# Normalisation, time mixing and the next normalisation as one stage, and two memsets fewer in the local layers

### What is the reference?

```python
h = _layernorm(x, axis=-1) * (1 + ca) + sa
x = x + ga * _L1_attn_ref(h, ...)          # the time mixing below
h = _layernorm(x, axis=-1) * (1 + cb) + sb
x = x + gb * _L1_ffn_ref(h, ...)           # two local attention layers, each with an MLP

# _L1_attn_ref
d = jnp.exp(-jnp.exp(time_decay))
new_state = xt + state * d                 # a scan over the tokens; prev is the state before the token
v_in = x * time_mix_v + prev * (1.0 - time_mix_v)
r_in = x * time_mix_r + prev * (1.0 - time_mix_r)
v = jnp.einsum('bsh,oh->bso', v_in, Wv)
r = jax.nn.sigmoid(jnp.einsum('bsh,oh->bso', r_in, Wr))
out = r * jnp.einsum('bsh,oh->bso', v, Wo)
```

### Which lines change?

The three stages become one, `mix_stage`, with one set of semaphores. The first normalisation gives out the reciprocal deviation block by block (logarithm, then exponential), the scan is split in two of 512 tokens with the second starting from the state of the first, and the mixing of block 0 stands ahead of the scan of block 1 in the order of VectorE. Three of the four parts of the selection of `XS` are cut finer; its first two copies stand between the updates of the two blocks. The normalisation of `XS` follows without a stage boundary, and its zeroing of the front of `YL` stands before the scaling of block 1. The loads ahead for the next stages are issued at the start of the joint stage. In the local layers the memsets of `kt` and `v` and the waits on them go.

```diff
@@ local layers (window_stage), GpSimd; PE, ACT and DVE lose their wait on s_ini
-                pool.memset(kt[:, :, :, :], 0.0).then_inc(s_ini, 1)
-                pool.memset(v[:, :, :], 0.0).then_inc(s_ini, 1)
-                pool.wait_ge(s_ini, 2)
@@ mixing_stage -> mix_stage, PE
+                for c in two:
+                    for k in range(DK):
+                        ins = pe.matmul(p_mean[c][:, :], g["ones"][:, :], X[:, k, tok(c)], start=(k == 0), stop=(k == DK - 1))
+                    ins.then_inc(s_mean, 1)
...
+                for c in two:
+                    pe.wait_ge(s_ve, 2 * c)
+                    pe.wait_ge(s_in, 4 * c + 2)
+                    for m in range(DK):
+                        for k in range(DK):
+                            ins = pe.matmul(p_v[m][:, :], wv[:, k, m * P:(m + 1) * P], inp[:, 0, k, tok(c)], start=(k == 0), stop=(k == DK - 1))
+                        ins.then_inc(s_v, 1)
+                    pe.wait_ge(s_xc, 2 * DK)
+                    pe.wait_ge(s_re, 2 * c)
+                    pe.wait_ge(s_in, 4 * c + 4)
...
+                pe.wait_ge(s_ve, 4)
+                for i in two:
+                    pe.wait_ge(s_own, 4 + i)
+                    for k in range(DK):
+                        ins = pe.matmul(p_v[i][:, 0:HB], g["ones"][:, :], XS[:, k, own(i)], start=(k == 0), stop=(k == DK - 1))
+                    ins.then_inc(s_mean3, 1)
@@ mix_stage, ACT
+                for c in two:
+                    act.wait_ge(s_var, c + 1)
+                    act.activation(lv[c][:, :], p_var[c][:, :], ACT.Ln, bias=g["bias"][:, 0:1]).then_inc(s_ln, 1)
+                    act.wait_ge(s_ln, c + 1)
+                    act.activation(rs[c][:, :], lv[c][:, :], ACT.Exp, scale=-0.5).then_inc(s_rs, 1)
...
+                decayed(0)
+                values_of(0)
+                decayed(1)
+                gates_of(0)
+                values_of(1)
+                gates_of(1)
+                act.preload_act_table_set(LN_EXP)
@@ mix_stage, DVE
-                dve.tensor_scalar(XS[:, :, :], X[:, :, later:later + BACK + OWN], half[:, 1:2], None, ALU.mult).then_inc(s_own, 1)
-                dve.wait_ge(s_own, 1)
-                dve.scalar_tensor_tensor(XS[:, :, BACK + PAD:], X[:, :, 0:LAST], half[:, 0:1], XS[:, :, BACK + PAD:], ALU.mult,
-                                         ALU.add).then_inc(s_own, 1)
+                for k in range(DK):
+                    scaled(0, k)
+                modulated(0)
+                scanned(0)
+                scaled(1, 0)
+                mixed(0, 0)
+                scaled(1, 1)
+                mixed(0, 1)
+                modulated(1)
+                scanned(1)
+                mixed(1, 0)
+                mixed(1, 1)
+                updated(0)
                 dve.wait_ge(s_load, 16 * len(ahead))
-                dve.wait_ge(s_x, 4)
+                dve.wait_ge(s_x, DK)
+                dve.tensor_scalar(XS[:, :, 0:front], X[:, :, later:later + front], half[:, 1:2], None, ALU.mult).then_inc(s_own, 1)
+                dve.tensor_scalar(XS[:, :, front:front + NB], X[:, :, 0:NB], half[:, 0:1], None, ALU.mult).then_inc(s_own, 1)
+                updated(1)
+                dve.wait_ge(s_x, 2 * DK)
+                dve.tensor_scalar(XS[:, :, front + NB:], X[:, :, NB:LAST], half[:, 0:1], None, ALU.mult).then_inc(s_own, 1)
+                dve.wait_ge(s_own, 3)
+                chosen(front, HB)
+                chosen(HB, BACK + OWN)
@@ build
-        norm_stage(nc, g, d, "n2", 1, 0, g["X"], own_y, T, NB)
-        mixing_stage(nc, g, d, local_loads[0] + mlp_loads[0])
-        norm_stage(nc, g, d, "n3", 1, 1, g["XS"], g["YL"], BACK + OWN, (BACK + OWN) // 2, front=True)
+        mix_stage(nc, g, d, local_loads[0] + mlp_loads[0])
```

More of the change, by code:

```diff
@@ L1355, in window_stage @@
         p_s = [s.ps(f"p_s{e}") for e in range(2)]
-        names = "ini gx pq pk pv qe ke ve sc mx ex rs pr tr tea teb o oe wo out ss ro sq x1 n rn a rt ad ahead".split()
-        (s_ini, s_gx, s_pq, s_pk, s_pv, s_qe, s_ke, s_ve, s_sc, s_mx, s_ex, s_rs, s_pr, s_tr, s_tea, s_teb,
+        names = "gx pq pk pv qe ke ve sc mx ex rs pr tr tea teb o oe wo out ss ro sq x1 n rn a rt ad ahead".split()
+        (s_gx, s_pq, s_pk, s_pv, s_qe, s_ke, s_ve, s_sc, s_mx, s_ex, s_rs, s_pr, s_tr, s_tea, s_teb,
          s_o, s_oe, s_wo, s_out, s_ss, s_ro, s_sq, s_x1, s_n, s_rn, s_a, s_rt, s_ad,
@@ L1433, in _ @@
             def _(pe):
-                pe.wait_ge(s_ini, 2)
                 def project_q(i):
@@ L1576, in _ @@
                 act.preload_act_table_set(EXP)
-                act.wait_ge(s_ini, 2)
                 def square(i, x):
@@ L1648, in _ @@
             def _(dve):
-                dve.wait_ge(s_ini, 2)
                 def norms(i, x):
@@ L1990, in _, with mix_stage, tok, ytok @@
                             n += 1
-def mixing_stage(nc, g, d, ahead):
+def mix_stage(nc, g, d, ahead):
     with ExitStack() as ctx:
         s = Scope(nc, ctx, "mx")
+        two = range(2)
+        HB = (BACK + OWN) // 2
         wv, wr, wo, pv = (g["mx_" + n] for n in ("wv", "wr", "wo", "pv"))
         dd, om = s.sb("dd", [P, DK]), s.sb("om", [P, 2, DK])
+        xc, sq = ([s.sb(f"{n}{i}", [P, DK, NB]) for i in two] for n in ("xc", "sq"))
+        lv, rs = ([s.sb(f"{n}{i}", [P, NB]) for i in two] for n in ("lv", "rs"))
         st = s.sb("st", [P, DK, TP])
-        tv = s.sb("tv", [P, 2, DK, T])
         inp = s.sb("inp", [P, 2, DK, T])
[L2004 to L2012, removed]
+        vv, rr, oo = (s.sb(n, [P, DK, NB]) for n in ("vv", "rr", "oo"))
+        p_mean, p_var, p_v = ([s.ps(f"{n}{i}") for i in two] for n in ("p_mean", "p_var", "p_v"))
+        p_r, p_w = p_mean, p_var
+        names = "load ini om d mean xc sq var ln rs xr y scan t in v ve r re w oo x own mean3 xc3 sq3 var3 ln3 rs3 xr3 y3 half".split()
+        (s_load, s_ini, s_om, s_d, s_mean, s_xc, s_sq, s_var, s_ln, s_rs, s_xr, s_y, s_scan, s_t, s_in, s_v, s_ve, s_r, s_re, s_w, s_oo,
+         s_x, s_own, s_mean3, s_xc3, s_sq3, s_var3, s_ln3, s_rs3, s_xr3, s_y3, s_half) = (s.sem(x) for x in names)
+        X, Y, XS, YL, half = (g[n] for n in ("X", "Y", "XS", "YL", "half"))
+        M = g["MOD"][:, 1, 0, :]
+        inputs = [(n, k) for n in two for k in range(DK)]
+        later = OWN_START[1] - BACK
+        front = BACK + PAD
+        def tok(c):
+            return slice(c * NB, (c + 1) * NB)
+        def ytok(c):
+            return slice(1 + c * NB, 1 + (c + 1) * NB)
+        def own(i):
+            return slice(i * HB, (i + 1) * HB)
         with nc.Block() as block:
@@ L2030, in _ @@
             def _(pe):
[L2031 to L2050, removed]
@@ new lines, in _ @@
+                for c in two:
[3 more added lines that the diff above has]
+                for c in two:
+                    pe.wait_ge(s_sq, c + 1)
+                    for k in range(DK):
+                        ins = pe.matmul(p_var[c][:, :], g["ones"][:, :], sq[c][:, k, :], start=(k == 0), stop=(k == DK - 1))
+                    ins.then_inc(s_var, 1)
@@ new lines, in _ @@
+                for c in two:
[8 more added lines that the diff above has]
+                    pe.wait_ge(s_in, 4 * c + 4)
+                    for m in range(DK):
+                        for k in range(DK):
+                            ins = pe.matmul(p_r[m][:, :], wr[:, k, m * P:(m + 1) * P], inp[:, 1, k, tok(c)], start=(k == 0), stop=(k == DK - 1))
+                        ins.then_inc(s_r, 1)
+                    pe.wait_ge(s_ln, 2)
+                    pe.wait_ge(s_ve, 2 * c + 2)
+                    pe.wait_ge(s_oo, 2 * c)
+                    for m in range(DK):
+                        for k in range(DK):
+                            ins = pe.matmul(p_w[m][:, :], wo[:, k, m * P:(m + 1) * P], vv[:, k, :], start=(k == 0), stop=(k == DK - 1))
+                        ins.then_inc(s_w, 1)
@@ new lines, in _ @@
+                pe.wait_ge(s_ve, 4)
+                for i in two:
+                    pe.wait_ge(s_own, 4 + i)
+                    for k in range(DK):
+                        ins = pe.matmul(p_v[i][:, 0:HB], g["ones"][:, :], XS[:, k, own(i)], start=(k == 0), stop=(k == DK - 1))
+                    ins.then_inc(s_mean3, 1)
+                pe.wait_ge(s_re, 4)
+                for i in two:
+                    pe.wait_ge(s_sq3, i + 1)
+                    for k in range(DK):
+                        ins = pe.matmul(p_r[i][:, 0:HB], g["ones"][:, :], sq[i][:, k, 0:HB], start=(k == 0), stop=(k == DK - 1))
+                    ins.then_inc(s_var3, 1)
@@ L2056, in _ @@
                 act.activation(dd[:, :], dd[:, :], ACT.Exp, scale=-1.0).then_inc(s_d, 1)
-                act.wait_ge(s_om, 1)
[L2058 to L2071, removed]
+                for c in two:
+                    act.wait_ge(s_xc, DK * (c + 1))
+                    act.activation(sq[c][:, :, :], xc[c][:, :, :], ACT.Square).then_inc(s_sq, 1)
@@ new lines, in _, with decayed @@
+                for c in two:
```

(99 more changed lines are left out.)

### Where does the old version spend its time?

One profiled execution on the slowest core, in us unless ns is written; L12 is line 12 of the kernel. 1 busy time (PEld: TensorE's weight loads), 2 busy tenths in 40 slices (PEclk: granted clock), 3 DMA queues, 4 the chain that ended last, 5 costly groups with the idle time before them and its releaser, 6 DMA issues. The chain is left out here.

```text
span 917.6 us, 12107 instructions; the slowest of 8 cores (911.5 to 917.6 us)
## 1 busy us (share of the span) xinstructions
PE 743.5 (81%) x4160; PEld 457.6 (50%) x4160; DVE 445.2 (49%) x1127; ACT 389.7 (42%) x849; POOL 104.1 (11%) x139
## 2 busy tenths in 40 slices
PE   5866999989659888779878375799976978999497
PEld 2412343433138777655444133466654754666386
DVE  3749778821435455640482633366642214466322
ACT  2510656666533334211332322666743317566331
POOL 1060000010000000000000001423210023232000
PEclk9965899999988998879999697999998979799887
DMA  8460920000400000010000532300000000000000
GB/s 219 165 140 15 178 76 13 8 10 11 138 1 1 1 2 1 1 48 0 1 1 0 170 106 78 117 1 2 1 1 0 1 1 0 1 1 2 1 0 24
DMA packets 25068, 35.24 MB, mean 38 GB/s; under 512 B 5304, under 2 KB 16056, under 8 KB 24880
## 3 DMA queue, kind: packets, MB, share of 16 engines
q1 hardware_dynamic: 25008, 34.47, 14.0%
HBM read 28.18 MB, written 3.70 MB: 35 GB/s over the span
## 5 line engine op out<-in xcount | busy, mean ns | idle before, releaser
L815 ACT ACTIVATE ca_pt<-ca_p_s 128x512 f32<-128x512 f32 (+3 forms) x192 | 79.7, 497 | 76.6 <-PE ca_p_s L689 65.3
L652 PE MATMUL ca_p<-ca_ks,ca_qs 96*128 96x512 bf16 (+3 forms) x152 | 51.3, 363 | 21.0 <-PEq L96 11.1
L833 DVE CUSTOM_DVE_ANT_0 g_Y<-ca_p,g_mqk 128x256 f32<-128x256 f32 (+3 forms) x98 | 45.6, 491 | 23.3 <-PE ca_p L652 13.9
L686 PE MATMUL ca_p_s<-ca_qs,ca_ks 99*128 99x512 bf16 (+3 forms) x192 | 51.4, 336 | 2.4 <-DMA ca_qs<-ca_mt 2.1
L1606 ACT ACTIVATE lo_pr<-lo_p_s,lo_nm 128x256 f32<-128x256 f32 (+1 forms) x80 | 35.9, 459 | 36.4 <-DVE lo_nm L1674 36.2
L652 PEld LDWEIGHTS ca_p<-ca_ks,ca_qs 96*128 96x128 bf16 x152 | 14.5, 101 | 62.9 <-DVE ca_mp L833 22.1
L698 PE MATMUL ca_p_o<-ca_pt,ca_vg 128*32 128x512 f32 (+3 forms) x384 | 41.7, 506 | 0.2
L1674 DVE TENSOR_REDUCE lo_nm<-lo_p_s 128x2 f32<-128x512 f32 (+1 forms) x40 | 24.7, 658 | 32.4 <-PE lo_p_s L1487 32.4
L1441 PE MATMUL lo_p_q<-lo_gx,g_lo_wq 128*128 128x128 f32 x176 | 28.8, 332 | 13.9 <-POOL lo_gx L1417 13.9
L836 DVE TENSOR_REDUCE ca_mp<-ca_p 128x1 f32<-128x512 f32 x54 | 35.2, 681 | 6.2 <-PE ca_p L652 5.8
L1423 POOL TENSOR_TENSOR lo_ta<-lo_xe,g_tab 128x512 f32<-128x512 f32 x22 | 27.9, 1269 | 76.2 <-ACT lo_xe L1587 74.9
(11 more groups left out here) (355 smaller groups left out, 1661.9 us busy)
## 6 DMA issues: line engine op xcount, KB each, us to landing
g_ml_w<-in_mlp_w_dram SPq DMA_DIRECT2D x2, 1536.0 KB, 14.6
ca_qs<-part_dram SPq DMA_DIRECT2D x18, 128.0 KB, 5.3
ca_ks<-part_dram SPq DMA_DIRECT2D x18, 128.0 KB, 7.3
g_wmod<-in_wmod_dram SPq DMA_DIRECT2D x1, 1536.0 KB, 12.9
part_dram<-sp_part SPq DMA_DIRECT2D x6, 256.0 KB, 2.9
part_dram<-g_part SPq DMA_DIRECT2D x6, 256.0 KB, 3.0
g_tab<-in_tab_dram SPq DMA_DIRECT2D x1, 1536.0 KB, 11.0
g_ml_w<-in_mlp_w_dram SPq DMA_DIRECT2D x2, 768.0 KB, 15.0
```

The lines of the kernel that those rows point to most:

```text
L652: pe.matmul(bank[:, 0:c1 - c0], qs[r][0:R0, j, t * P:(t + 1) * P], ks[r][0:R0, j, c0:c1], start=True, stop=True).then_inc(s_s1, 1)
L686: ins = pe.matmul(p_s[j][:, c0:512], ks[u][0:R0 + 3, j, kt * P:(kt + 1) * P], qs[u][0:R0 + 3, j, n * 512 + c0:(n + 1) * 512], start=True, ...
L815: act.activation(pt[:, st % 2, j, c0:512], p_s[j][:, c0:512], ACT.Exp).then_inc(s_ex, 1)
L833: ins = dve.tensor_tensor_reduce(kept[:, n % 2, 0:c1 - c0], bank[:, 0:c1 - c0], mqk[:, 512 - (c1 - c0):512], 1.0, -3.0e38, ALU.add, ALU.ma ...
```

### How fast was the old version?

| what | before |
|---|---|
| median of 3 runs | 923.79 us (920.93 to 923.82) |
| the profiled execution | 919.66 us; span of its slowest core 917.6 us |
| share of the span busy: PE, DVE, ACT, POOL | 81%, 49%, 42%, 11% |
| normalisation before the mixing | 497.7 to 512.1 us of the span |
| mixing stage | 512.9 to 548.2 us |
| normalisation after the mixing | 549.0 to 563.3 us |
| PE busy, granted clock: 497 to 513 us | 7.38 of 16 us, 0.88 |
| 513 to 524 us | 3.26 of 11 us, 0.50 |
| 524 to 549 us | 20.25 of 25 us, 0.91 |
| 549 to 566 us | 8.02 of 17 us, 0.70 |

### Did it help?

Change in run time: -2.6%.

| | kernel before | kernel after | ratio (95% interval) |
|---|---|---|---|
| first comparison, medians | 922.91 us | 899.18 us | 0.9741 (0.9720 to 0.9762) |
| second comparison, another profile of each, medians | 917.82 us | 898.39 us | 0.9791 (0.9775 to 0.9807) |

The change saves 23.7 us (2.6% of 922.9) by the medians of the first comparison (23.9 us by its ratio) and 19.4 us (2.1% of 917.8) by those of the second; 906.5 us had been forecast, with 902.5 to 911 as the range. In some runs the cores of one die show a lower clock and the time is longer (one of the four of the kernel after took 916.8 us, two of thirteen of the kernel before 997 and 1000, two of the four with the joint stage alone 989 and 990), and the ratios and their intervals leave such runs out.

A forecast was written before the change was run, and what follows sets the result against it. It took the joint stage as a chain through DVE, ACT and PE with no engine full, PE setting the pace from the first product. Stage 13.5 plus memsets 3.8 gave 17.3 off 923.8: 906.5 us, 902.5 to 911 in 8 of 10 cases.

The forecast's parts named there:

- the last term of its sum: Ahead of the first window in both local layers: two memsets of 0.95 us gone, 1.9 us each layer, 3.8 together.
- The chain to the first product: Start of the joint stage, up to the first mixing product: PE starts near 512.5 instead of 520.74, about 8 us earlier.
- take what they took: Mixing products of the joint stage: the clock has still fallen, so their time stays, about 3.4 us each; no saving.
- The tail: Last update to stage end: 2.5 us at the start, about 1.3 on the mean at full clock, 1.5 from the exponential.
- The clock behind the change: Local layers after the joint stage: no term in the sum; a lower clock there was named only as a risk.
- The feared way to the other side: Local layers: denser work lowers the clock from about 0.9 by a twentieth, adding 15 to 19 us, for 925 us.
- the sum of 17.3: Whole kernel: 13.5 us from the joint stage and 3.8 from the memsets, taken off 923.8 us.

The follow-up runs named there:

- the joint stage alone: The kernel after with the two memsets and the waits on them put back in the local layers: 904.7 and 905.3 us, beside 917.7 before.

### Why was the prediction wrong in size and right in direction?

The main cause of the measured outcome is the joint stage: it took 50.4 us where its three parts had taken 65.5 (65.4 on the same core). Of those 15.1 us, 8.1 are the earlier first mixing product (14.9 instead of 23.0 us after the start), 1.1 the products at the better clock, and 5.9 the shorter way from the last update to the end. With the joint stage alone the kernel took 904.7 and 905.3 us instead of 917.7. The rest comes with the memsets and lies in and around the local layers: with the memsets also out, 898.4.

The step of the prediction that failed is the last term of its sum: the memsets at a fixed 3.8 us, with TensorE's clock behind the stage held as it was. In its place the runs showed 6.6 us for the memsets on top of the joint stage (905.0 to 898.4) and nothing for them without it. That is 2.8 us, partly made up elsewhere; the larger part of the miss, about 5 us, is the level of the kernel before from which the sum was taken off, told at the end.

- **The chain to the first product was right.** The prediction added up the chain to the first mixing product, with an exponential that follows its own logarithm, the scaling, half a scan and two mixed inputs to 8 us; measured, 8.1. Durations of the kernel before were enough for it: no engine was full there, and VectorE did the same operations in another order.
- **The products "take what they took": wrong by 1.1 us.** The prediction left the products' time as it was, at the low clock. The first eight matmuls took 5.23 us instead of 6.35 (6.23 on the same core). TensorE had been idle for 6.76 us instead of 14.84, and the clock stood at 0.50 for 6.9 us around them instead of 17.1. The Trainium skill, "TensorE: Matmul & The Clock Gate", Part 1, says that the slow clock is the resting state and that activity releases it; the traces agree, as the stretches at 0.50 looked at here follow or hold a wait of TensorE (14.84 and 6.76 us at the first product, 1.5 us and shorter ones in the first local layer).
- **The tail was right in mechanism and short in size.** Said of the way from the last update to the end of the stage: 2.5 us at the start, 1.3 on the mean at full clock, 1.5 from the exponential that no longer waits for the other block, 5.3 together. Measured: the last update to the mean 0.9 instead of 3.3 us (2.3 saved), and from the mean to the end of the stage 10.7 instead of 14.2 (3.6 saved, against 2.8). On one core the mean gave its 1.3 us (4.90 to 3.62), and what stood behind it 2.2: the scaling began 2.75 us after the first matmul of the variance instead of 4.73, and what follows it took 4.3 instead of 4.6. With only the tail as before, the way from the last update to the first window was 5.3 us longer.
- **The memsets: the term of 3.8 us was the step that failed.** The prediction took the duration of the two memsets, 1.9 us ahead of each of the two local layers, as what the kernel gains. The wait is 1.8 us shorter ahead of each layer, but that isn't what the kernel gains. Both pairs out of the kernel before saved nothing (917.61 against 917.71 us), because the first local layer took 128.7 us instead of 123.6 at a clock of 0.91 instead of 0.97 (and the first MLP stood at 0.87 instead of 0.93), which ate the two shorter waits and the 2.9 us that the second layer gained. Out of the second layer alone they saved 5.4 us (912.45 against 917.82). On top of the joint stage they were worth some 6.6 us (905.0 to 898.4); on core 3 that is 1.8 and 1.8 us of waits, 1.7 in the first layer (125.6 to 123.9) and 2.0 in the second (115.2 to 113.2), 7.3 together, and the slowest core got less. So a term that was taken as a constant depends on what the kernel has ahead of it. The traces show the stretches at half clock move; what decides where they fall stays open.
- **The clock behind the change was held constant, and this is the same error at large.** The sum had no term for it. In the kernel after, the first layer kept its time (123.9 against 123.6) and the second took 113.2 us instead of 116.2, at 0.92 instead of 0.90. With two levels, twice the missing share of the clock times the length is the time at half clock: the second layer had 23 us of it and then 18. The Trainium skill, "TensorE: Matmul & The Clock Gate", Terms, prices throttled time by one less the share of the clock that is left. By that rule of the Trainium skill those 5 us are an estimate of 2.6 us; 3.0 were measured, which agrees. For the first layer with both memset pairs out it gives an estimate of about 8 us, and 5.1 were measured.
- **The feared way to the other side did not come.** The prediction priced a lower clock in the local layers, by a twentieth, at 925 us. With the whole change the clock moved up in the second layer and stayed in the first. With the joint stage alone it did fall in the first, from 0.97 to 0.95, and cost 2.0 us there.
- **Some 4 us of the first comparison did not come again.** In the first profile of the kernel before, cores 0, 1, 6 and 7 stood at 0.81 for 35 to 37 us of the last MLP, and it took 55.4 to 56.9 us there and 51.0 to 51.4 on the other cores. A second profile of the same kernel had none of it, and the second comparison gave 19.4 us instead of 23.7 with nearly the same time after (899.2, 898.4). That this stretch made the whole difference between 922.9 and 917.8 is not shown, as the timed runs of the first comparison have no traces; the one profiled run took 919.7, and that of the kernel after, whose slowest core lost some 4 us at 0.81 in the joint stage, 899.9.

Against 917.8 us the sum of 17.3 would have given 900.5; measured, 898.4. The miss of 7.3 us is thus about 2 us of size and about 5 us of another level. The 2 us are a difference of larger parts: on one core the stage gave 14.9 instead of 13.5 and the second layer 3.0 that no term held, while in both profiles of the kernel after the slowest core, whose clock differs from that of most others, gave some of it back. The level: the forecast stood on 923.8 us before, 6.0 more than 917.8, and the time after differed by 0.8 between the comparisons. The stage and the second layer are shown by the traces, while the share of the level is argued from two medians.

### What carries over to other kernels?

A chain that restarts at a stage boundary is priced well by adding up durations of the kernel before, if no engine is full; here 8 us were forecast and 8.1 measured. A wait of TensorE is not worth its length: with 1.8 us less ahead of both layers the kernel gained 0, and with 1.9 less ahead of the second alone 5.4 us, as the stretches at half clock moved behind them, so an edit in front of a long stage with short waits has to be measured with everything else in place, and one found worthless alone may pay in company. A comparison should be repeated with the kernel before on another occasion, and the per-core clock of both profiled runs read, before the last half per cent is explained.

### What did the runs show of the hardware?

- Where the half-clock stretches fall is nearly fixed by the program. In the kernel before, two profiles of eight cores each gave 123.6 to 123.7 us for the first layer and 116.2 for the second on all sixteen; with both memset pairs out, all eight cores had 128.7 to 128.8. It is not always fixed: with the memsets out of the second layer only, four cores took 113.0 us for it and four 107.4, with the same program and the same times up to it. In two profiles of the kernel after, thirteen of sixteen cores had 123.6 to 124.1 us for the first layer, the others 124.8 to 126.0.
- The second layer is able to run in 107.3 us (clock 0.98, some 4 us at half clock) instead of 116.2: four cores did with the memsets out of it only, and one core in a profile of the kernel after. Nothing here says how to get that on every core.
- There is a third level. The Trainium skill, "TensorE: Matmul & The Clock Gate", Part 1, tells of a peak-current limit at 13/16 of the clock that takes a whole die when several of its cores run dense matmuls. The level agrees (0.81); the extent does not: in the kernel before, cores 0 and 1 stood at it in the last MLP, and cores 2 and 3 of the same die stood at 0.99 or 1.00 in the like stretch. Whether the level seen here is that limit is not shown.
